# ScalarE instead of VectorE casts half of the Gelu outputs in the early expert tiles

**Profiler page.** The page is one execution under the profiler, slowest core; times in us unless marked ns, Lnnn a source line. Parts: engine busy times, 40 slices in busy tenths (PEclk is TensorE's granted clock), DMA queues, the critical chain, the costliest instruction groups (busy, mean ns, idle before and its releaser), DMA issues.

```text
span 1013.4 us, 32781 instructions
## 1 busy us (share of the span) xinstructions
PE 924.7 (91%) x13118; PEld 653.1 (64%) x13118; DVE 903.0 (89%) x1666; ACT 807.7 (80%) x1279; POOL 164.5 (16%) x163
## 2 busy tenths in 40 slices
PE   3889999999899999989999999999768988999995
PEld 2456567677566766756676676667556756777773
DVE  6999999999999999999999999999979999666663
ACT  5888889888888898888889888978677877566662
POOL 3020000002200003230000402003004252223322
PEclk9999999999999999999999999999999999999998
DMA  8700000170000018000001500001384463322221
GB/s 276 200 2 2 2 3 2 40 198 23 3 1 2 2 50 231 23 1 2 2 2 51 168 24 2 2 2 45 126 306 114 122 192 89 48 46 50 46 43 22
DMA packets 51458, 64.96 MB, mean 64 GB/s; under 512 B 3392, under 2 KB 47312, under 8 KB 51184
## 3 DMA queue, kind: packets, MB, share of 16 engines
q1 hardware_dynamic: 43648, 53.07, 17.1%
q0 software_dynamic: 7232, 9.60, 5.5%
q10 hardware_dynamic: 432, 0.19, 0.1%
HBM read 33.80 MB, written 29.05 MB: 62 GB/s over the span
## 4 chain that ended last, share of the span: by engine, by line
DVE 50%; PE 26%; ACT 10%; issue 7%; DMA 4%; SPq 1%; POOL 1%; DVEq 0%; POOLq 0%; ACTq 0%
DVE space L911 18%; DVE space L906 8%; DVE w L846 7%; ACT space L734 4%; PE ps L306 4%; PE ps L1372 3%; PE ps L1330 3%; DMA out<-xf 3%; PE ps L1435 2%; PE ps L298 2%; ACT space L727 2%; PE ps L300 2%; PE ps L299 2%; PE ps L308 2%; DVE space L919 2%
## 5 line engine op out<-in xcount | busy, mean ns | idle before, releaser
L734 ACT ACTIVATE space<-space 128x1024 f16<-128x1024 f32 x256 | 267.8, 1055 | 77.5 <-DVE space L906 77.0
L911 DVE SCALAR_TENSOR_TENSOR space<-space 128x1024 f16<-128x1024 f16 x256 | 311.7, 1220 | 12.6 <-ACT space L734 11.8
L727 ACT ACTIVATE space<-ps 128x1024 f32<-128x1024 f32 x256 | 247.5, 1023 | 11.7 <-PE ps L1372 11.4
L1389 PE MATMUL ps<-w,space 128*128 128x65 f16 x2048 | 212.0, 194 | 29.7 <-DVE space L911 22.4
L1389 PEld LDWEIGHTS ps<-w,space 128*128 128x128 f16 x2048 | 187.9, 98 | 59.7 <-issue 30.7
L1391 PE MATMUL ps<-w,space 128*128 128x64 f16 x2048 | 211.7, 192 | 0.0
L1393 PE MATMUL ps<-spare,space 128*128 128x65 f16 x2048 | 211.5, 194 | 0.0
L1391 PEld LDWEIGHTS ps<-w,space 128*128 128x128 f16 x2048 | 187.0, 98 | 9.4 <-issue 0.3
L1372 PE MATMUL ps<-w 64*128 64x512 f16 x1536 | 188.6, 379 | 0.0
L1393 PEld LDWEIGHTS ps<-spare,space 128*128 128x128 f16 x2048 | 187.2, 97 | 0.0
L906 DVE TENSOR_SCALAR space<-space 128x1024 f32<-128x1024 f32 x256 | 166.2, 688 | 3.7 <-ACT space L727 2.8
(11 more groups left out here) (214 smaller groups left out, 1475.7 us busy)
## 6 DMA issues: line engine op xcount, KB each, us to landing
rows_by_expert<-blank SPq DMA_DIRECT2D x32, 530.0 KB, 11.5
w_even<-in_L_ffn_fc_w SPq DMA_DIRECT2D x12, 512.0 KB, 4.8
w_odd<-in_L_ffn_fc_w SPq DMA_DIRECT2D x12, 512.0 KB, 6.7
xf<-rows_by_expert SPq DMA_DIRECT2D x39, 132.5 KB
w_even<-in_ctx SPq DMA_DIRECT2D x4, 1024.0 KB, 6.2
space<-in_L_ffn_fc_w SPq DMA_DIRECT2D x8, 512.0 KB, 8.2
x<-in_x SPq DMA_DIRECT2D x4, 512.0 KB, 6.9
space<-in_L_xattn_Wkv SPq DMA_DIRECT2D x2, 1024.0 KB, 13.8
```

The lines of the kernel that those rows point to most:

```text
L727: act.activation(expo[:, u % E_RING], ps[:, bank:bank + 2, :].rearrange("p a b -> p (a b)"), ACT.Exp, scale=DH ** -0.5, bias=math.log(LO_S ...
L734: act.activation(p_hi[:, u % P_RING], expo[:, u % E_RING], ACT.Copy, scale=1 / LO_SCALE).then_inc(hi_done, 1)
L911: dve.scalar_tensor_tensor(out=p_lo[:, u % P_RING], in0=p_hi[:, u % P_RING], scalar=-LO_SCALE, in1=expo[:, u % E_RING], op0=ALU.mult, op1= ...
L1389: pe.matmul(o_ps(h, n, OW), p_hi[:, slot, w], vals[:, parity, st, h, 0:OW], start=st == 0 and n == 0, stop=False, skip_group_check=True)
```

**Starting point.**

| what | value |
|---|---|
| median of 3 runs | 1017.95 us (1016.04 to 1019.2) |
| profiled execution | 1015.14 us, its span 1013.4 us |
| TensorE busy | 924.7 us (91%) |
| VectorE busy | 903.0 us (89%) |
| ScalarE busy | 807.7 us (80%) |

**Reference program.**

```python
x = x + xattn(layernorm(x), ctx)
# experts, on xf = layernorm(x), and normed once more for each expert
a = gelu(hdn @ fc1_w[e] + fc1_b[e])
y = a @ fc2_w[e] + fc2_b[e]
out = out + y * comb[:, e:e + 1]
```

**Modification.** In the early tiles a new function `cast` makes the high part of the first half on ScalarE, right behind that half's Gelu; VectorE waits for its semaphore and only subtracts. The second half and the later tiles are as they were, and the counts of VectorE's own semaphore are adapted.

```diff
+    def cast(self, act, t):
+
+        if t >= 1:
+            act.wait_ge(self.hid_used, 2 * (t - 1) + 1)
+        act.wait_ge(self.gelu_done, 2 * t + 1)
+        act.activation(self.hid_hi[:, 0], self.hid[:, 0], ACT.Copy).then_inc(self.hid_cast, 1)
...
-        dve.tensor_copy(self.hid_hi[:, half], self.hid[:, half]).then_inc(self.hid_hi_done, 1)
-        dve.wait_ge(self.hid_hi_done, 2 * t + half + 1)
+        if t < EARLY and half == 0:
+            dve.wait_ge(self.hid_cast, t + 1)
+        else:
+            done = t + 1 if t < EARLY else EARLY + 2 * (t - EARLY) + half + 1
+            dve.tensor_copy(self.hid_hi[:, half], self.hid[:, half]).then_inc(self.hid_hi_done, 1)
+            dve.wait_ge(self.hid_hi_done, done)
         dve.tensor_tensor(self.hid_lo[:, half], self.hid[:, half], self.hid_hi[:, half], ALU.subtract).then_inc(self.hid_done, 1)
...
         X.gelu(act, 0, 0)
+        act.wait_ge(acc_set, LAST * 16)
+        X.cast(act, 0)
         act.wait_ge(pv_done, UNITS_ALL)
...
             if t + 1 < TILES:
                 X.gelu(act, t + 1, 0)
+            if t + 1 < EARLY:
+                X.cast(act, t + 1)
             if t in GATE_TURN:
                 gate_copy(LAST, GATE_TURN.index(t))
```

More of the change, by code:

```diff
@@ L167, in __init__ @@
         self.x_turned, self.x_hi_done, self.x_lo_done, self.picked = sem("x_turned"), sem("x_hi_done"), sem("x_lo_done"), sem("picked")
-        self.h_ready, self.gelu_done, self.hid_hi_done, self.hid_done, self.hid_used = (
-            sem("h_ready"), sem("gelu_done"), sem("hid_hi_done"), sem("hid_done"), sem("hid_used"))
+        self.h_ready, self.gelu_done, self.hid_hi_done, self.hid_cast, self.hid_done, self.hid_used = (
+            sem("h_ready"), sem("gelu_done"), sem("hid_hi_done"), sem("hid_cast"), sem("hid_done"), sem("hid_used"))
         self.y_half_done, self.y_sum_done, self.y_done, self.row_added = (
```

**Effect.** About level: a run takes 0.35% less time than it did.

| what | before | after |
|---|---|---|
| median | 1018.23 us (20 runs) | 1014.39 us (20 runs) |
| lowest to highest | 1014.36 to 1019.59 us | 1013.66 to 1017.17 us |
| ratio, 95% interval | | 0.9965 (0.9958 to 0.9972) |
| profiled execution, span | 1015.14, 1013.4 us | 1014.71, 1013.0 us |

The changed kernel is 3.8 us faster by the medians. A second comparison (the fifth experiment) gave 0.9973 (0.9963 to 0.9984), and the two intervals overlap. The two profiled executions differ by 0.43 us only. So whoever subtracts one page from the other sees almost nothing of the change: the delays that are made before the first expert tile have to be taken off first, as the first experiment shows.

What follows compares the result with a forecast made beforehand. VectorE was taken to pace the early tiles until 846 us, TensorE after. Savings of 1.8 and 2.1 us less 0.5 us at the table loads gave 3.4 us, or 1014.5 us, range 1012 to 1017.3.

Steps and rivals of the forecast that it cites:

- VectorE paces the early tiles, and each cast on its path is worth 0.45 us: Until 846 us TensorE waits 12.4 us for VectorE's subtraction; each early tile's moved cast frees 0.45 us of VectorE.
- Which casts count: Nine of sixteen first-half casts lie on the path: four before 791 us (1.8 us), five from 811 to 845 (2.1 us).
- those listed as bringing nothing: Two TensorE-bound tiles at the start and near 795, one waiting for GpSimd's norm chain, and those behind 846 us: no gain.
- ScalarE has room for the cast: In early tiles ScalarE mostly fits the copy: Gelu ends long before VectorE comes, and the delayed weight cast has microseconds spare.
- The cast costs 0.5 us ahead of the table load: From 798 to 807 us the chain runs on ScalarE; the cast between Gelu and table load costs 0.5 us.
- A saving made before 846 us carries to the end: TensorE is busy without gaps after 846 us, so earlier savings should reach the end and later ones should not.
- The other side: ScalarE late in most tiles, 1021.5 us: Cast ahead of the second weight cast delays ScalarE: sixteen times 0.48 us, half hidden, some 1021.5 us; chance of slower 0.05.
- the gain comes from the clock instead: Experiments' rival: TensorE kept busier loses less time to low-clock stretches within the early tiles; no chance given.

Runs made afterwards that it cites:

- fifth experiment: The full change timed once more beside runs of the kernel before: 1014.4 us, ratio 0.9973 (0.9963 to 0.9984).
- first experiment: The kernel before, unchanged, run again for a second trace: 1017.18 us, ratio 1.001 (0.9999 to 1.0022).

**Why the prediction was right, and which of its steps missed.**

The forecast was 1014.5 us, a gain of 3.4 us (ratio 0.9966), and 1014.39 us was measured, a ratio of 0.9965. That the two agree to 0.1 us is luck in part: two later sets of runs of the kernel before have medians of 1016.35 and 1016.77 us, against the 1018.23 us of the comparison, and a second comparison of both kernels gave a gain of 2.4 us by the medians, a ratio of 0.9973 (0.9963 to 0.9984). The main cause of the gain is that VectorE's cast left the path that paces the early tiles. With VectorE's cast left out in the tiles 1 to 15 and nothing given to ScalarE, the kernel took 1013.98 us, a ratio of 0.9968 (0.9956 to 0.9979), which the interval doesn't tell from the full change; with ScalarE's cast added and VectorE's kept, it took 1018.43 us, a ratio of 1.0016 (1.0004 to 1.0027). Together the two would give 0.9984, less gain than the full change has by its middle value, so the sizes are known less well than the cause. The point-by-point account:

- *VectorE paces the early tiles, and each cast on its path is worth 0.45 us.* Right. With the change made, TensorE's waits for VectorE between 752 and 846 us fell from 12.4 to 8.0 us (9.0 in a second trace), and in the four traces in which VectorE's cast is gone from the tiles 9 to 12, the first half of each of these tiles gains 0.44 to 0.46 us on before, measured from the half ahead of it.
- *Which casts count.* Right in sum, not in each place. From tile 1 to the Gelu ahead of ScalarE's two table loads (ACT_TABLE_LOAD, from 803 to 808 us) the two traces of the full change gained 1.36 and 1.63 us, where three casts, 1.35 us, had been counted. From tile 8 to tile 12 they gained 1.87 and 2.12 us, where 2.1 had been counted. But the first half of tile 8 brought 0.01 us and not the 0.3 counted for it, with ScalarE nearly late: ScalarE was late there, and VectorE waited 0.36 us for its cast in one trace and 0.37 in the other. With VectorE's cast left out and none on ScalarE, it brought 0.46 us. Tile 8's second half brought 0.19 and 0.20 us, for which nothing had been counted. The casts counted and those listed as bringing nothing make fifteen; tile 7's, ahead of the table loads, is missing, and what its first half gained was lost again there. Tile 0's share of 0.45 us can't be read from a trace, as the start of tile 0 moves by 0.6 to 2.6 us between traces.
- *ScalarE has room for the cast.* Right. With ScalarE's part alone TensorE's waits for VectorE were 10.6 us, no more than before, and the jump in the trace, 0.79 us, was at the table loads. The ratio of 1.0016 is 1.6 us; the rest of that is not traced to ScalarE.
- *The cast costs 0.5 us ahead of the table load.* The mechanism was right, the size too small. The stretch from the Gelu ahead of the two loads to the one behind them takes 8.30 us in before and without ScalarE's cast, and 9.01 and 9.02 us with it: 0.72 us. The forecast used 0.48 us, at which an ordinary instruction follows a copy. The new cast is followed by an ordinary instruction after 0.54 us and by the table load after 0.65, as the load doesn't start before the 0.63 us of the cast are over; the cast itself starts 0.08 us later behind the Gelu than the load did in before (1.28 against 1.20 us). The Trainium skill (*ScalarE: Activation LUTs*, "What ACT_TABLE_LOAD costs") says that an ACTIVATE without pointer operands takes 186 ns and 0.833 ns per element, 613 ns here by an estimate from these figures of the Trainium skill, and that neighbouring ACTIVATEs overlap by some 93 ns. The trace agrees: 630 ns, and 0.63 - 0.54 = 0.09 us of overlap. The Trainium skill's 1283 ns for the load, in the same section, is also the 1.28 us of the trace.
- *A saving made before 846 us carries to the end.* This step failed in part. In one trace of the full change it carried: 2.53 us gained from tile 1 to tile 12, 2.65 at tile 16. In another, 3.04 us were gained and only 1.88 were left. In that one, TensorE paused at 839 to 841 us for VectorE's table of the later tiles, as it does in before, but the granted clock was 0.57 in the four microseconds after (1.00 in before), at a place where TensorE had just become the pacing engine: 1.65 us were lost in one half tile. The same loss, 1.2 to 1.6 us, is in the traces of VectorE's part alone, of the change in the tiles 8 to 15 alone and in the tiles 0 to 7 alone, and in neither of two traces of the kernel before. Part of what VectorE saves is so given back by TensorE's clock. With the change in the tiles 0 to 7 alone the kernel took 1016.84 us, a ratio of 1.000 (0.9989 to 1.0012), where the sum had 1.3 us for these tiles; in its trace 0.96 us were gained from tile 1 to the second half of tile 7, and 1.23 us went behind the pause. How often this happens was not measured, as only the profiled executions show where the clock is low; that the total still came near the forecast is therefore not explained to the last microsecond.
- *The other side: ScalarE late in most tiles, 1021.5 us.* (Half of sixteen times 0.48 us is 3.84 us, which gives 1021.8 us.) It didn't come; between 752 and 846 us VectorE waited for the new cast three times, 2.9 us in all, 2.28 of it in tile 1, which TensorE paces.

That the gain comes from the clock instead falls for the traced executions, since both traces of before run at a granted clock of 1.00 from 765 to 846 us, and the full change at 0.91 and 0.90 from 811 to 846 us. The untraced ones speak against it too: of the runs of the second comparison with a mean granted clock of 0.987 to 0.989, the six with the change took 1013.66 to 1014.77 us and the seven without it 1016.13 to 1019.15 us.

What stays open: why the times of before spread over 5 us and those of the full change mostly over 1.6 us (19 of 20 runs between 1013.66 and 1015.30). The traces of before are of 1015.14 and 1016.48 us, so its runs near 1018 us are not explained. Two traces of the full change began tile 1 at 2.17 and 1.54 us late and were within 0.14 us of each other at tile 16, since the one that was early lost more to the clock at tile 12; in two traces of before the 1.3 us between them stayed. Two traces of each are too few to call that the reason.

**What to carry to other kernels.**

A cast moved from the pacing engine to one with idle time was worth its start-to-start time here (0.45 us) for an instance on the path, and nothing that lasted for the others; count the instances in the chain of waits, and look for the places where the receiving engine is itself the path (0.72 us lost at the table loads) or only just in time (0.01 us gained at tile 8). Read a gain of a few microseconds from the start times of a repeated instruction in both traces, beginning behind the last point where the change has not yet acted, and take two traces of the old kernel. Where the pacing engine changes right behind a pause of TensorE, don't count on the whole saving arriving.

**What the runs showed of the hardware that was not expected.**

The same pause of TensorE just ahead of tile 12 (2.14 to 2.22 us in all eight traces) was followed by a granted clock of 1.00 in the two traces of before, in one of the full change and in that of ScalarE's part alone, and by 0.50 to 0.7 in the other four, for 2 to 4 us. The first four had tile 12 between 0.4 us earlier and 4.2 us later than the first trace of before, the others 1.5 to 1.7 us earlier or 2.8 us later; no run shows what decides it. Where the granted clock was 0.57, the 512-column product took 582 ns against 378. In one trace of the full change a stretch of low clock at 818 to 822 us cost nothing, since VectorE set the pace there; one at 842 to 846 us cost 1.65 us.
